# First batch of a gated cross-attention block re-staged in 16 steps, with its loads and its branch moved

**Profile.** How to read it: one execution, slowest core, us unless ns; L and a number is a source line. 1 busy time by engine, 2 the same in 40 slices (tenths; PEclk the granted TensorE clock), 3 DMA queues, 4 the chain that set the end, 5 groups by cost and what they waited for, 6 DMA issues and landing times.

```text
span 872.8 us, 14509 instructions
## 1 busy us (share of the span) xinstructions
PE 788.5 (90%) x4244; PEld 350.7 (40%) x4244; DVE 586.2 (67%) x1176; ACT 503.2 (58%) x1537; POOL 325.8 (37%) x361
## 2 busy tenths in 40 slices
PE   6586713889999999999999999999999999999998
PEld 4232200334444444444444444444444444434443
DVE  5676684747776876777676777686877587855431
ACT  1366665359617981699159933994389528951330
POOL 2015453224542453254425442443435342452230
PEclk9798855989999999999999999999999999999999
DMA  9844655505563447334742565336524653552001
GB/s 347 263 163 117 170 133 104 138 4 96 100 157 107 84 86 181 108 60 90 175 133 48 96 149 133 79 72 147 132 83 77 130 139 89 97 110 73 12 1 49
DMA packets 237591, 98.90 MB, mean 113 GB/s; under 512 B 214536, under 2 KB 220280, under 8 KB 237432
## 3 DMA queue, kind: packets, MB, share of 16 engines
q1 hardware_dynamic: 234776, 89.09, 43.7%
q10 hardware_dynamic: 2784, 9.44, 3.0%
HBM read 36.46 MB, written 11.54 MB: 55 GB/s over the span
## 4 chain that ended last, share of the span: by engine, by line
PE 77%; ACT 7%; DVE 6%; SPq 3%; DMA 3%; issue 3%; POOL 1%; DVEq 0%; ACTq 0%; POOLq 0%
PE big L1180 54%; PE big L1362 19%; ACT prob L670 3%; PE sc L1271 3%; PE aux L1289 2%; SPq L411 1%; DMA pt<-in_wq 1%; SPq L394 1%; DVE p L976 1%; ACT p L680 1%; DVE amax_q L1014 1%; DVE xa L910 1%; DVE prob L960 1%; ACT wg_hi L636 1%; ACT stage_b L696 0%
## 5 line engine op out<-in xcount | busy, mean ns | idle before, releaser
L563 POOL TENSOR_TENSOR stage_a<-stage_b,stage_a 128x512 f16<-128x512 f32 x96 | 111.2, 1158 | 295.1 <-ACT stage_a L703 295.1
L1180 PE MATMUL big<-xt,wg_hi 128*128 128x512 f16 x768 | 183.7, 382 | 5.9 <-issue 5.9
L1180 PE MATMUL big<-xt,wu_hi 128*128 128x512 f16 x768 | 182.6, 381 | 0.0
L670 ACT ACTIVATE prob<-prob,nmax 128x77 f32<-128x77 f32 x512 | 176.3, 350 | 8.0 <-DVE nmax L967 8.0
L1362 PE MATMUL big<-wd_hi,stage_a 128*128 128x512 f16 x768 | 169.8, 379 | 0.2 <-POOL stage_a L563 0.2
L988 DVE SCALAR_TENSOR_TENSOR stage_b<-stage_b,big 128x512 f32<-128x512 f32 x96 | 65.7, 685 | 104.0 <-ACT stage_b L696 104.0
L1180 PEld LDWEIGHTS big<-xt,wu_hi 128*128 128x128 f16 x768 | 74.3, 98 | 94.3 <-issue 7.8
L1362 PEld LDWEIGHTS big<-wd_hi,stage_a 128*128 128x128 f16 x768 | 73.7, 98 | 93.9 <-issue 5.5
L1180 PEld LDWEIGHTS big<-xt,wg_hi 128*128 128x128 f16 x768 | 70.9, 98 | 91.6 <-issue 7.8
L680 ACT ACTIVATE p<-prob 128x616 f16<-128x616 f32 x128 | 90.6, 714 | 16.6 <-POOL prob L551 13.5
L551 POOL TENSOR_TENSOR prob<-prob,rsums 128x308 f32<-128x308 f32 x128 | 94.1, 754 | 14.9 <-DVE rsums L972 14.9
(11 more groups left out here) (125 smaller groups left out, 958.7 us busy)
## 6 DMA issues: line engine op xcount, KB each, us to landing
xa<-in_x SPq DMA_DIRECT2D x9, 1024.0 KB, 5.4
out<-x SPq DMA_DIRECT2D x28, 256.0 KB, 2.1
stage_a<-in_wg_t ACTq DMA_DIRECT2D x1, 3072.0 KB, 13.4
stage_b<-in_wu_t ACTq DMA_DIRECT2D x1, 3072.0 KB, 24.3
stage_a<-in_wd_t SPq DMA_DIRECT2D x1, 3072.0 KB, 12.8
x<-in_x SPq DMA_DIRECT2D x12, 256.0 KB, 2.8
x<-in_x ACTq DMA_DIRECT2D x12, 256.0 KB, 2.7
wd_lo<-in_ctx_t SPq DMA_DIRECT2D x2, 616.0 KB, 7.1
```

Of the source, the lines that this page charges most:

```text
L563: pool.tensor_tensor(h_lo[:, m, :], hf[:, m % 2, :], h_hi[:, m, :], ALU.subtract).then_inc(h_lo_done, 1)
L670: ins = act.activation(cols, cols, ACT.Exp, bias=nmax[:, c % 2, t, j:j + 1], accum_out=psums[:, c % 2, t, j:j + 1])
L1180: mm = pe.matmul(bank, lhs, rhs, start=(n == 0), stop=(n == len(pairs) - 1))
```

**Starting point.**

| | before |
|---|---|
| time, median of 3 | 874.21 us |
| profiled execution | 874.6 us, span 872.8 us |
| mean granted TensorE clock | 0.957 |
| PE busy | 788.5 us (90%) |
| DVE busy | 586.2 us (67%) |
| ACT busy | 503.2 us (58%) |
| POOL busy | 325.8 us (37%) |

**Reference program.**

```python
x = x + tanh(g_xattn) * attention(layernorm(x), ctx, ctx, mask, Wq, bq, Wk, bk, Wv, bv, Wo, bo)   # 16 heads of 32
x = x + tanh(g_ffn) * ffn(layernorm(x), w_gate, w_up, w_down)
# attention: q, k, v = x Wq + bq, ctx Wk + bk, ctx Wv + bv; scores / sqrt(32), masked to -1e9, softmax, times v, Wo, bo
# ffn: w / 127; silu(x wg^T) * (x wu^T), times wd^T.  x: (8, 512, 512), ctx: (8, 77, 512), weights f32 or int32
```

**Modification.** Batch 0 gets a schedule of its own: 16 steps, one for each chunk and tile, on every engine, with 4 more for what trails. The start loads x and Wq ahead of Wk and the context. Only half of the keys (batches 0 to 3) is made before the first scores. The loads of the gate, up and down weights, the store of the keys and the first residual go to ScalarE's queue. Keys and values take fewer DMAs. High parts of integer weights use a constant scale, ahead of their maximum; the case beyond 2048 does them again. TensorE's branch on the flag stands ahead of the last weighing of batch 0, so that this, the projection and the queries of batch 1 are inside both copies.

```diff
-V_STEPS = {s: s for s in range(B)}
-SCALE_STEPS = {4: [WU], 5: [WO], 9: [WD]}
+FIRST_STEPS = KD * TT
+ALL_STEPS = FIRST_STEPS + 5
+WEIGH_STEP = [4 * c + 7 for c in range(KD)]
+V_STEP = [0, 1, 3, 4, 6, 8, 9, 11]
+LARGEST_STEPS = {0: [(WG, 1)], 1: [(WG, 2), (WG, 3)], 4: [(WU, 0)], 5: [(WU, 1), (WU, 2)], 6: [(WU, 3)],
+                 8: [(WO, 0)], 9: [(WD, 0)], 11: [(WD, 1)], 13: [(WD, 2)], 14: [(WD, 3)]}
+ACROSS_STEPS = {2: WG, 7: WU, 9: WO, 15: WD}
+SPLIT_STEPS = {0: [(WG, 1)], 3: [(WG, 2)], 4: [(WG, 3)], 6: [(WU, 0), (WU, 1)], 7: [(WU, 2)], 8: [(WU, 3)],
+               10: [(WO, 0)], 13: [(WD, 0)], 14: [(WD, 1)]}
+BRANCH_STEP = WEIGH_STEP[KD - 1]
# SyncE: the start
-            sp.dma_start(wk_sb, wk.rearrange("(k p) n -> p k n", p=P)).then_inc(wk_loaded, 16)
...
             load_x(0)
             sp.dma_start(pt_sb[:, :, :], wq.rearrange("(k p) n -> p k n", p=P)).then_inc(wq_loaded, 16)
+            for dst, src in ((bq_sb, bq), (bk_sb, bk)):
+                sp.dma_start(dst[:, :], src).then_inc(bias_loaded, 16)
+            sp.dma_start(wk_sb, wk.rearrange("(k p) n -> p k n", p=P)).then_inc(wk_loaded, 16)
...
+            turn_layernorm(0, 0)
             sp.dma_start(wv_sb, wv.rearrange("(k p) n -> p k n", p=P)).then_inc(wv_loaded, 16)
# SyncE: the first batch
+            def first_batch():
+                for n in range(3, FIRST_STEPS + 3):
+                    c, t = (n - 3) // TT, (n - 3) % TT
...
+                    elif t == 0:
+                        sp.wait_ge(pv_done, c)
+                    turn_tile(0, c, t)
...
# ScalarE
+            def first_batch():
+                for n in range(ALL_STEPS):
+                    if n < FIRST_STEPS:
+                        exps(0, n // TT, n % TT)
+                    if 2 <= n < FIRST_STEPS + 2:
+                        high_probs(0, (n - 2) // TT, (n - 2) % TT)
+                    if n - 1 in WEIGH_STEP:
+                        high_attn(0, WEIGH_STEP.index(n - 1))
+                    if n - 1 in V_STEP:
+                        high_values(V_STEP.index(n - 1))
...
+                    if n == 5:
+                        act.wait_ge(w_hi_done, 2)
+                        act.wait_ge(w_lo_done, 2)
+                        act.dma_start(stage_a[:, :].rearrange("p (m n) -> p m n", m=MH),
+                                      wd_t.rearrange("(m p) n -> p m n", p=P)).then_inc(wd_loaded, 16)
# ScalarE: high parts of the integer weights
-                split_weights(n, hi[:, :, :].rearrange("p k n -> p (k n)")[:, cols], src[:, cols], quarter == 3)
+                act.wait_ge((wg_loaded, wu_loaded, wd_loaded)[n - WG], 16)
+                ins = act.activation(hi[:, :, :].rearrange("p k n -> p (k n)")[:, cols], src[:, cols], ACT.Identity,
+                                     scale=W_TOP / EXACT)
# TensorE
+            def first_batch():
+                for n in range(BRANCH_STEP):
+                    if n in ACROSS_STEPS:
+                        across(GROUP_OF[ACROSS_STEPS[n]])
+                    if n in WEIGH_STEP:
+                        weigh_values(0, WEIGH_STEP.index(n))
+                    if n < TT * (KD - 1) and n % TT in (1, 2):
+                        scores(0, n // TT + 1, n % TT - 1)
...
             def overlapped(lo_parts):
+                weigh_values(0, KD - 1)
+                project(0)
+                front(1, 0)
+                pe.wait_ge(w_lo_done, len(HI_ORDER))
+                pe.wait_ge(lo_cleared, 6)
                 with pe.Fori(1, B - 1) as b:
-                    slots(b, True, lo_parts)
+                    slots(b, lo_parts)
                     front(b + 1, b)
...
-            front(0)
-            slots(0, False)
-            front(1, 0)
-            pe.wait_ge(w_lo_done, len(HI_ORDER))
+            first_batch()
             pe.wait_ge(flag_done, 1)
             beyond = pe.value_load(flags[0:1, 3:4], min_val=0, max_val=1)
```

More of the change, by code:

```diff
@@ L253, in attention_block @@
         flags_done = sem("flags_done")
+        int_pow_done = sem("int_pow_done")
+        split_again = [sem(f"split_again{f}") for f in range(3)]
+        h_scale_done = sem("h_scale_done")
         stats_done = [sem("stats1_done"), sem("stats2_done")]
@@ L359, in load_keys @@
                 sp.wait_ge(scores_done, 2 * KD * b)
[L360 to L364, removed]
+                for j in range(HPC):
+                    part = slice(HD * j, HD * (j + 1))
+                    sp.dma_start(k_rows[part, :, CT * j:CT * (j + 1)], k_v[b, part]).then_inc(k_loaded, 16)
             def load_mask(b):
@@ L421, in load_residual @@
                 sp.dma_start(x1[:, t, :], x_v[f + 1, :, t, :]).then_inc(res_loaded[t], 16)
[L423 to L432, removed]
-                        load_values(0)
[L434 to L439, removed]
+            def first_batch():
+                for n in range(3, FIRST_STEPS + 3):
+                    c, t = (n - 3) // TT, (n - 3) % TT
+                    if c == 0 and t == 0:
+                        sp.wait_ge(pad_set, 1)
+                        sp.wait_ge(q_lo_done, KD)
+                    elif t == 0:
+                        sp.wait_ge(pv_done, c)
+                    turn_tile(0, c, t)
+                    if n == 3:
+                        store_values(0)
+                        store_values(1)
+                        load_values(0)
+                    elif n - 2 in V_STEP:
+                        store_values(V_STEP.index(n - 2))
+                    if n == 9:
                         sp.wait_ge(w_hi_done, 3)
@@ L452, in first_slots @@
                 for half in (0, 1):
-                    sp.wait_ge(v_stored[half], 16 * 4 * B // 2)
+                    sp.wait_ge(v_stored[half], 16 * 2 * B // 2)
                 turn_layernorm(1, 0)
@@ L497, in _ @@
             sp.dma_start(gates[:, 1:2], g_ffn.partition_broadcast(P)).then_inc(small_loaded, 16)
+            turn_layernorm(0, 0)
             sp.dma_start(wv_sb, wv.rearrange("(k p) n -> p k n", p=P)).then_inc(wv_loaded, 16)
-            load_mask(0)
-            turn_layernorm(0, 0)
             sp.wait_ge(const_set, 3)
             sp.wait_ge(k_lo_done, 1)
[L503 to L507, removed]
+            for j in range(HPC):
+                part = slice(HD * j, HD * (j + 1))
+                sp.dma_start(k_rows[part, :, CT * j:CT * (j + 1)], k_parts[part, :, 0:CT]).then_inc(k_first, 16)
             sp.dma_start(x1[:, :, :], wo.rearrange("(k p) n -> p k n", p=P)).then_inc(wo_loaded, 16)
             load_x(1)
-            first_slots()
+            first_batch()
             with sp.Fori(1, B - 1) as b:
@@ L579, in clear, with slots @@
                 pool.memset(lo[:, count * half:count * (half + 1), :], 0.0).then_inc(lo_cleared, 1)
-            def slots(b, swiglu):
+            def first_batch():
+                for n in range(ALL_STEPS):
+                    if 1 <= n <= FIRST_STEPS:
+                        normalise(0, (n - 1) // TT, (n - 1) % TT)
+                    if n - 1 in V_STEP:
+                        low_values(V_STEP.index(n - 1))
+                    for w, half in CLEAR_STEPS.get(n, []):
+                        if w == 0:
+                            pool.wait_ge(k_lo_done, 2)
+                        elif w == 1:
+                            pool.wait_ge(k_done, 2 * KD)
+                            pool.wait_ge(amax_done, READY[GROUP_OF[KB]])
+                        else:
+                            pool.wait_ge(v_done, B)
+                        clear(w, half)
+                    if n == 12:
+                        pool.wait_ge(tgate_done, 1)
+                        pool.wait_ge(bo_loaded, 16)
+                        pool.tensor_scalar(bo_sb, bo_sb, tgate[:, 0:1], None, ALU.mult).then_inc(bo_scaled, 1)
+                    if n == 13:
+                        layernorm_scale1(1)
+                residuals(0)
+            def slots(b):
                 for s in range(SLOTS):
-                    if swiglu and 1 <= s <= G_SLOTS:
+                    if 1 <= s <= G_SLOTS:
                         if s == 1:
@@ L594, in slots, with residuals @@
                             normalise(b, c, 3)
[L595 to L611, removed]
+                    if s == G_SLOTS + 1 and (not isinstance(b, int) or b < B - 1):
                         layernorm_scale1(b + 1)
+                residuals(b)
+            def residuals(b):
                 for t in range(TT - 1):
@@ L633, in _, with split_weights @@
         def _(act):
-            def split_weights(n, dst, src, last=True):
+            def split_weights(n, dst, src):
                 act.wait_ge(scale_done, SCALE_ORDER.index(n) + 1)
-                ins = act.activation(dst, src, ACT.Identity, scale=wscale[:, n:n + 1])
-                if last:
-                    ins.then_inc(w_hi_done, 1)
+                act.activation(dst, src, ACT.Identity, scale=wscale[:, n:n + 1]).then_inc(w_hi_done, 1)
             def high_layernorm(n, i):
@@ L684, in high_values @@
```

(159 more changed lines are left out.)

298 lines of the change are left out of this document (157 added, 141 removed).

**Predicted.** TensorE, busy without a gap from 177 us on, was taken to bound the kernel, so only the first 177 us could shrink: start 16, first batch 11, branch 6, together 33 us off 874.2, so 841 us, range 826 to 858.

**Effect.** The kernel now needs 0.51% less time.

| | before | after |
|---|---|---|
| time, median (8 runs each) | 874.7 us | 870.56 us |
| ratio, 95% interval | | 0.9949 (0.9936 to 0.9963) |
| profiled execution | 874.6 us, span 872.8 us | 870.41 us, span 868.6 us |
| mean granted TensorE clock | 0.957 | 0.963 |
| PE / DVE / ACT / POOL busy | 788.5 / 586.2 / 503.2 / 325.8 us | 787.2 / 590.1 / 502.5 / 326.9 us |

The change makes the kernel 0.5% faster, 4 us, where 33 were forecast. Six events in the two traces tell where the gain went. The rows of the first fence are from the chain that ended last of the kernel after (start, duration, what); then come the first gate products on TensorE's timeline, before and after, and the two down products in the chain, before and after.

A forecast was written before the change was run, and what follows sets the result against it.

The forecast's parts named there:

- The loop behind 177 us is untouched: TensorE from 177 us on: busy without a gap, 686 of 693 us at clock 1.00, and not touched by the change.
- x and Wq first give 16 us by the first exponentials, 14 of them by the first query: Start: queries near 25 us instead of 39.26, first scores at 41 to 43; first exponentials, before at 60.81, some 16 us earlier.
- The term for the query: Start: turns of x from about 15 us, so queries start near 25 us instead of 39.26.
- Twenty steps of 3.7 us, the batch is 11 us shorter: First batch, before from 60.81 to 146.7 us: 20 steps of 3.7 us end near 118, a further 11 us gained.
- The branch ahead of the last weighing falls in idle time: 6 us: TensorE's 5.93 us stand ahead of its first gate: with the branch ahead of the last weighing, 6 us gained.
- The other side: First batch: new step order and loads on ScalarE's queue stall turns and weighings, cancelling the start's gain; 877 us, slower 0.03.
- One reading of the prediction: First 177 us of the kernel before: TensorE often idle and half of the time at a low clock.

**Why the prediction was wrong.**

The direction was right, faster, and the size was not: 841 us (826 to 858) was forecast and 870.56 measured. The main cause of the outcome is that only the new place of TensorE's branch gave a net gain. With the branch alone put back behind the queries of batch 1, the kernel took 875.14 us, ratio 1.0006 to the kernel before. Everything else in the change adds up to nothing: 8.6 us were won by the first query, and most of that was lost to a 3 MB load issued too early, and more to a 1 MB load ahead of the last turns and to a slower operation in the loop. With these three mended the kernel takes 854.93 us, still 14 us above the forecast: its first exponentials come 9.6 us earlier and not 16, and its first batch, from there to the end of the last weighing, takes 83.6 us (85.9 before) and not some 75.

**The loop behind 177 us is untouched.** This failed. The diff made the factor of the hidden product a scalar in a tile. The operation, 12 times in a batch, went from 686 to 745 ns and the batch in the loop from 90.89 to 91.36 us, which gave 2.3 us back over five batches. With the factor a constant again the kernel took 867.1 us and the batch 90.93. TensorE had hardly a gap there before (busy for 453.1 of 454.5 us), but VectorE's work ran close enough behind it that the delay reached one wait: in each batch of the changed kernel TensorE stood 0.4 us for turned exponentials, 1.8 us in five batches, and not at all before or with the constant.

**x and Wq first give 16 us by the first exponentials, 14 of them by the first query.** Measured were 8.6 by the first query and 2.7 by the first exponentials, and this last is 0.7 to 2.7 over five profiles in which nothing differs up to there. The first scores, put at 41 to 43 us, began at 55.26, as before. The term for the query was too large because the turns of x, though begun 9 us earlier, still took 13.0 us to issue amid the loads (12.9 before); what would shorten that was not tried. The other 6 us were lost to a collision that the prediction did not look for. It counted when the first keys would be ready and not what would be in flight: the new order issues the 3 MB Wu load 1 us ahead of the last of the small copies into the key blocks, which then took 10.34 us to land instead of 1.9 to 3.1. With that load issued behind the keys they landed in 2.2 us, the first exponentials came at 51.23 us (9.6 earlier than in the kernel before, still not 16), and the kernel took 861.95 us, 8.6 less. The two DMAs come from different engines' queues. The Trainium skill, "DMA: Bandwidth & Descriptors", section "Issuing engines are not separate DMA queues", says that DMAs started by different engines run on the same 16 DMA engines and interleave; the 10.34 us against 2.2 agree.

**Twenty steps of 3.7 us, the batch is 11 us shorter.** This was the largest miss. From the first exponential to the end of the last weighing the batch took 89.4 us (58.1 to 147.5), before 85.9 (60.8 to 146.7); 75 or so had been forecast. The length scatters, as with the branch put back it was 84.5 us, but it came near 75 in no run. The step took the busy sums (VectorE some 65 us, measured 66.4 in this stretch) and a guess of how well they would fill. The sum was right and did not set the pace: with 11 maxima of 1.74 us cut short the time moved by 0.9 us and with 3 MB of Wd cut to 256 KB by 1.0, both within the noise, with both cuts by 3.2, where the intervals still overlap, and with three quarters of the value products gone as well by 7.6, which is clear of it. So neither VectorE's list nor the Wd load alone holds the batch; that several limits of nearly the same length lie over each other fits these numbers, but what sets the pace was not found. One wait did have a place: the last turns landed 6.18 us after their issue, beside the 1 MB load of the first residual. With this load moved behind the last weighing the last weighing started 2.9 us earlier and the kernel took 867.24 us, 3.3 less, with an interval that touches that of the changed kernel.

**The branch ahead of the last weighing falls in idle time: 6 us.** Right as to the stand. TensorE's stand of 5.93 us ahead of its first gate is gone, and with it the clock's fall: before, the granted clock was 0.50, the level of 1.2 GHz, in the 3.6 us behind the stand, and the first eight gate products took 3.57 us; after, the clock was 1.00, the 2.4 GHz level, and eight took 1.90. The forecast put this second part at nothing. The first gate starts 4.8 us earlier and the second part of the first down product 6.8 us. That the whole came to 4.6 us (875.14 with the branch put back against 870.56), and so near the 6 of the forecast, is partly luck: the last weighing started 3.0 us earlier with the branch put back (143.48 against 146.47 us), a cost of the new place that was not in the forecast and whose cause stays open. The stand does not belong to the start of the loop, which in the changed kernel follows the queries of batch 1 without one. The Trainium skill, "Runtime: NRT & Kernel Launch", section "Instruction fetch mechanics", says that a taken branch whose target has not been fetched makes the engine wait for that fetch. By that rule the stand belongs to the branch; the trace agrees, as 5.46 us of it came back with the branch alone. How much of it is the fetch, and how much the reading of the flag, no run here shows.

**The other side** that was named, turns and weighings stalled by loads on ScalarE's queue so that the batch stretches by what the start gains, is close to what happened (+0.8 us at the last weighing), though the largest loss was at the key copies and not at the turns. It had been weighed as an outlier, together with a lost branch gain, and got 0.03.

The sum as measured, in the profiled executions: first exponentials -2.7, batch +3.5, so +0.8 at the last weighing; the projection and queries behind it +0.3 and the stand -5.9, so -4.8 at the first gate; the clock and what follows it up to the first down product -2.0; the loop +2.3; together 4.5 us under the kernel before, and 4.2 at the end of the span. One reading of the prediction was off without touching the sum: over the first 177 us of the kernel before the mean granted clock was 0.80, so TensorE was at the low level for some 40% of that time and not for half.

**What to carry to other kernels.**

When loads are moved, list what small, waited-for DMA will be in flight beside each big one, on every queue and not only on its own; here a 3 MB load beside four copies of 38.5 KB cost 8.6 us, twice the net gain of 4.1. Where no engine is full in a stage, its busy sums did not give its length here, so take the measured length of the stage and subtract only waits that are named in its chain. And read a diff for small changes inside a loop that "is not touched": one operand there, 96 times, weighed more than half as much as the net result.

**What the runs showed of the hardware.**

- VectorE's product of an SBUF and a PSUM tile of 128x512 in f32 took 686 ns with a constant factor and 745 with the factor read from a 128x1 tile.
- A branch of TensorE between two long bodies cost a stand of 5.5 to 5.9 us, and 1.7 us more for the first eight gate products behind it (3.57 us at a granted clock of 0.50, the 1.2 GHz level, against 1.90 at 1.00, the 2.4 GHz level).
- Four turns of 128x1024 took 13 us to issue beside loads of 1 to 3 MB, whether begun at 15 or at 24 us; a single turn with no large load in flight took 1.23 us to issue.
- Copies of 38.5 KB landed in 2.2 us, and in up to 10.3 us where a 3 MB load from another engine's queue had been issued 1 us ahead of the last of them.
